# Part of a table gather moved from GpSimd's indirect DMAs to SyncE's single-row DMAs

**Profile.** The page is one execution under the profiler, slowest core; times in us unless marked ns, Lnnn a source line. Parts: engine busy times, 40 slices in busy tenths (PEclk is TensorE's granted clock), DMA queues, the critical chain, the costliest instruction groups (busy, mean ns, idle before and its releaser), DMA issues. The chain is left out here.

```text
span 10574.2 us, 147419 instructions
## 1 busy us (share of the span) xinstructions
PE 8004.0 (76%) x39744; PEld 6199.8 (59%) x39744; DVE 5639.8 (53%) x35342; ACT 5376.5 (51%) x16589; POOL 7843.6 (74%) x8211
## 2 busy tenths in 40 slices
PE   5777777777777777777777777777777777777777
PEld 3555655566556556555565565565655655655555
DVE  5545545555555455555554554555555645545542
ACT  3455555555555555555555455555555554555553
POOL 5777777777777777777777777777777777777773
PEclk7888888888888888888888888888888887888887
DMA  3333333333333333333333333333333333333331
GB/s 110 106 106 106 105 106 106 105 106 105 105 106 105 106 106 105 106 106 105 106 105 106 105 105 106 106 105 106 105 105 106 105 106 106 105 106 106 105 106 47
DMA packets 431000, 1102.58 MB, mean 104 GB/s; under 512 B 135360, under 2 KB 168128, under 8 KB 430336
## 3 DMA queue, kind: packets, MB, share of 16 engines
q0 software_dynamic: 393216, 1074.27, 35.3%
q1 hardware_dynamic: 37312, 24.28, 0.8%
HBM read 1093.81 MB, written 4.19 MB: 104 GB/s over the span
## 5 line engine op out<-in xcount | busy, mean ns | idle before, releaser
L381 POOL DMA_INDIRECT ring<-table,idx_g x7656 | 7330.1, 957 | 2359.4 <-issue 2295.1
L447 PE MATMUL G<-ring,diag 128*128 128x256 f32 x16384 | 4921.9, 454 | 1570.2 <-DMA ring<-table,idx_g 1109.5
L447 PEld LDWEIGHTS G<-ring,diag 128*128 128x128 f32 x16384 | 3552.3, 226 | 2635.2 <-DMA ring<-table,idx_g 1360.5
L759 ACT ACTIVATE diag<-ident,w_g 128x128 f32<-128x128 f32 x8192 | 2586.2, 390 | 1032.8 <-PE G L447 1028.2
L1056 DVE SCALAR_TENSOR_TENSOR junk<-iota,posf,ci 128x54 f32<-128x54 f32 x7680 | 1557.4, 269 | 11.2
L1056 DVE DVE_READ_ACCUMULATOR junk<-iota,posf,ci 128x1 f32 x7680 | 607.6, 79 | 0.0
L1272 DVE COPY idx_g<-idx_a 128x128 uint32<-128x128 uint32 x64 | 15.8, 246 | 1105.9 <-issue 1059.2
L381 POOL DMA_INDIRECT ring<-table,idx_l x512 | 485.3, 948 | 156.1 <-issue 138.8
L973 DVE FIND_INDEX8 topi<-top,sims 128x8 uint32<-128x128 f32 x2048 | 554.6, 281 | 0.0
L970 DVE MAX8 top<-sims 128x8 f32<-128x128 f32 x2048 | 483.8, 276 | 8.6 <-ACT sims L705 6.2
L775 ACT ACTIVATE catt<-catt,cnm 128x128 f32<-128x128 f32 x1024 | 394.8, 387 | 180.6 <-DVE cnm L1139 178.6
(11 more groups left out here) (250 smaller groups left out, 11638.0 us busy)
## 6 DMA issues: line engine op xcount, KB each, us to landing
ring<-table,idx_g POOLq DMA_INDIRECT x7656
ring<-table,idx_l POOLq DMA_INDIRECT x512
params_sb<-params SPq DMA_DIRECT2D x1, 6010.0 KB, 17.7
ax<-x SPq DMA_DIRECT2D x64, 64.0 KB, 2.7
aadj<-adj SPq DMA_DIRECT2D x64, 64.0 KB, 2.6
cadj<-adj SPq DMA_DIRECT2D x64, 64.0 KB
out<-dres SPq DMA_DIRECT2D x64, 64.0 KB
ring<-factors SPq DMA_DIRECT2D x1, 1024.0 KB, 8.0
```

Source lines behind the costliest of these rows:

```text
L381: pool.indirect_dma_start(out=m.ring[:, n % RING, k, :], out_offset=None, in_=dram["table"], in_offset=bass.IndirectOffsetOnAxis(ap=column ...
L447: last = pe.matmul(m.G0[:, 0:ROW], m.diag[:, groups_before(h, r) % DIAGS, k, :], m.ring[:, n % RING, k, :], start=(r == 0 and k == 0), sto ...
L759: last = act.activation(m.diag[:, before % DIAGS, k, :], m.ident[:, :], ACT.Copy, scale=m.w_g[:, at:at + 1])
```

**Starting point.**

- time, median of 3: 10550.07 us (10545.92 to 10552.24)
- the profiled execution: 10576.1 us, span 10574.2 us
- mean granted TensorE clock: 0.847 of full speed
- busy PE / PEld / DVE / ACT / POOL: 76 / 59 / 53 / 51 / 74 % of the span
- GpSimd's gathers (line 381): 7656 of 957 ns and, of the carried groups, 512 of 948 ns
- SyncE's waits for the stored output to land: 131.9 us in 62 waits

**Reference program.**

```python
def _L0_ffn_ref(x, Wq_pk, pk_keys, Wq, keys_table, values_table, Wo):
    ...
    kv_scores, indices = _pk(x, Wq_pk, pk_keys)          # [64, 128, 8, 16] each
    offsets = jnp.arange(HEADS, dtype=indices.dtype) * NUM_KV
    ind = indices + offsets[None, None, :, None]
    k = jnp.einsum('bnhk,bnhkd->bnhd', kv_scores, keys_table[ind])
    v = jnp.einsum('bnhk,bnhkd->bnhd', kv_scores, values_table[ind])
    sim = jnp.einsum('bihd,bjhd->bhij', q, k)
    ...                                                  # causal softmax, times v
    return out @ Wo

x = x + _L0_gnn_ref(_layernorm(x, axis=-1), adj, ...)
x = x + _L0_ffn_ref(_layernorm(x, axis=-1), ...)
x = x + _L1_gnn_ref(_layernorm(x, axis=-1), adj, ...)
x = x + _L1_ffn_ref(_layernorm(x, axis=-1), ...)
return x
```

**Change tried.** The last three columns of the last head (BY_ROW = 3) leave the ring and go to a tile of their own, `rows`. Two of them, and the upper 64 tokens of the first, are fetched by SyncE: at the start of the turn TensorE transposes the three columns of indices, VectorE multiplies them by the bytes of a row and makes integers of them, and SyncE reads them, 32 to a batch, into registers and issues one DMA of 1 KB for each, 320 in a turn. SyncE starts with them once the carried groups of the turn before have been summed (they read the same tile), then stores the output and waits for its rows at the end of the turn. The lower 64 tokens of the first of the three columns come by one GpSimd gather of 64 partitions. So GpSimd issues 125 gathers of 128 rows and one of 64 rows in a turn, where it issued 128. CARRIED goes from 2 to 3, and the semaphore counts follow.

```diff
--- before.py
+++ after.py
@@ -27,6 +27,7 @@
 F32 = mybir.dt.float32
 I32 = mybir.dt.int32
 U32 = mybir.dt.uint32
+U8 = mybir.dt.uint8
 ALU = mybir.AluOpType
 ACT = mybir.ActivationFunctionType
 AX = mybir.AxisListType
@@ -65,13 +66,17 @@
 G_LAG = 3
 SLOTS = 2 * HEADS * GROUPS
 EARLY = 6
-CARRIED = 2
+CARRIED = 3
 IN_TURN = HEADS * GROUPS - CARRIED
 DIAGS, DIAG_AHEAD = 4, 6
 JUNK = 4
 FOLD_KEYS, FOLD = 6, 14
 FINAL, FINAL_SLOTS = 36, 5
 VECTOR_HEADS = ()
+BY_ROW = 3
+SHARED = 64
+LOAD = 32
+ROW_BYTES = 4 * ROW
 
 
 PARAMS = [
@@ -115,6 +120,7 @@
 SIGNALS = """
 cols_in keys_in load_done const_done fold_row fold_mm fold_keys fold_out
 vector_steps scalar_steps
+row_ps row_idx row_in
 early_idx hand_idx hand_w hand_h2T hand_kv
 a_x_in a_adj_in a_var a_rstd a_h a_hT_ps a_hTa a_scores a_alpha a_p a_pT_ps a_pT a_o a_h2
 a_h2T_ps a_h2T a_sim_ps a_sims a_wdiff a_wexp
@@ -185,6 +191,8 @@
     m.idx_a = sb("idx_a", [128, HEADS * TOPK], U32)
     m.idx_g = sb("idx_g", [128, HEADS * TOPK], U32)
     m.idx_l = sb("idx_l", [128, CARRIED * GROUP], U32)
+    m.row_idx = sb("row_idx", [BY_ROW, 128], U32)
+    m.rows = sb("rows", [128, BY_ROW, ROW])
     m.w_a = sb("w_a", [128, HEADS * TOPK])
     m.w_g = sb("w_g", [128, HEADS * TOPK])
     m.kv_g = sb("kv_g", [128, HEADS, ROW])
@@ -349,8 +357,10 @@
     def gathered_by(graph, n):
 
 
-        per_turn = HEADS * GROUPS // RING
-        return (graph * per_turn + n // RING + 1) * (16 * GROUP)
+        short = BY_ROW - 1 if n % RING == RING - 1 else 0
+        per_turn = HEADS * TOPK // RING - short
+        so_far = (n // RING + 1) * GROUP - (short if n == HEADS * GROUPS - 1 else 0)
+        return (graph * per_turn + so_far) * 16
 
 
     c_at = {(9 * k) // 4: k for k in range(26)}
@@ -368,19 +378,48 @@
                 sp.dma_start(m.factors[:, KEY_COLS:], dram["factors"][:, KEY_COLS:]).then_inc(s["load_done"], 16)
             if do_c:
                 sp.dma_start(m.cadj[:, :], dram["adj"][c]).then_inc(s["c_adj_in"], 16)
+
+            def fetch_rows(column, part):
+
+                tokens = slice(part * LOAD, (part + 1) * LOAD)
+                _, found = nc.values_load_multi_w_load_instructions(
+                    m.row_idx[column:column + 1, tokens], engines=[mybir.EngineType.SP],
+                    min_val=0, max_val=(HEADS * NK_HEAD - 1) * ROW_BYTES, skip_runtime_bounds_check_because="two key numbers and a head number")
+                for j, at in enumerate(found):
+                    token = part * LOAD + j
+                    sp.dma_start(m.rows[token:token + 1, column, :].bitcast(U8),
+                                 dram["table_bytes"][:, bass.ds(at, ROW_BYTES)])\
+                        .then_inc(s["row_in"], 16)
+
+            if do_g:
+                sp.wait_ge(s["row_idx"], 1)
+                if do_c:
+                    sp.wait_ge(s["g_carried"], CARRIED)
+                for column in range(BY_ROW):
+                    for part in range(SHARED // LOAD if column == 0 else 0, 128 // LOAD):
+                        fetch_rows(column, part)
             if do_d:
                 sp.wait_ge(s["d_out"], 1)
                 sp.dma_start(dram["out"][d], m.dout[:, :]).then_inc(s["d_stored"], 16)
                 sp.wait_ge(s["d_stored"], 16)
+            if do_g:
+                sp.wait_ge(s["row_in"], 16 * (128 * BY_ROW - SHARED))
 
         @block.gpsimd
         def _(pool):
             def gather(n, columns):
 
-                for k in range(GROUP):
+                for k in range(GROUP - (BY_ROW if n == HEADS * GROUPS - 1 else 0)):
                     pool.indirect_dma_start(
                         out=m.ring[:, n % RING, k, :], out_offset=None, in_=dram["table"],
                         in_offset=bass.IndirectOffsetOnAxis(ap=columns[:, k:k + 1], axis=0),
+                    ).then_inc(s["gathered"][n % RING], 16)
+                if n == HEADS * GROUPS - 1:
+
+                    k = GROUP - BY_ROW
+                    pool.indirect_dma_start(
+                        out=m.rows[0:SHARED, 0, :], out_offset=None, in_=dram["table"],
+                        in_offset=bass.IndirectOffsetOnAxis(ap=columns[0:SHARED, k:k + 1], axis=0),
                     ).then_inc(s["gathered"][n % RING], 16)
 
             if fold:
@@ -444,8 +483,10 @@
             def sum_group(h, r, n):
 
                 for k in range(GROUP):
+                    at = k - (GROUP - BY_ROW)
+                    by_row = n == HEADS * GROUPS - 1 and at >= 0
                     last = pe.matmul(m.G0[:, 0:ROW], m.diag[:, groups_before(h, r) % DIAGS, k, :],
-                                     m.ring[:, n % RING, k, :],
+                                     m.rows[:, at, :] if by_row else m.ring[:, n % RING, k, :],
                                      start=(r == 0 and k == 0), stop=(r == GROUPS - 1 and k == GROUP - 1))
                 return last
 
@@ -656,6 +697,9 @@
                                          start=(q == 0), stop=(q == KC - 1))
                     last.then_inc(s["d_f_ps"], 1)
 
+            if do_g:
+                transpose(m.A0[0:BY_ROW, 0:128], m.chosen[:, HEADS - 1, TOPK - BY_ROW:], 128)\
+                    .then_inc(s["row_ps"], 1)
             if do_c:
 
                 for n in range(IN_TURN, HEADS * GROUPS):
@@ -1278,6 +1322,9 @@
                 dve.wait_ge(s["hand_h2T"], 1)
             if do_g:
                 step(dve.tensor_copy(m.hand_g[:, :, :], m.hand_a[:, :, :]))
+            if do_g:
+                dve.wait_ge(s["row_ps"], 1)
+                dve.tensor_scalar(m.row_idx[:, :], m.A0[0:BY_ROW, 0:128], float(ROW_BYTES), None, ALU.mult).then_inc(s["row_idx"], 1)
             for slot in range(SLOTS):
                 if do_a:
                     stage_a(slot)
@@ -1296,7 +1343,8 @@
 
 
 def two_layers(nc, x, adj, table, params, factors, out, graphs=B):
-    dram = {"x": x, "adj": adj, "table": table, "params": params, "factors": factors, "out": out}
+    dram = {"x": x, "adj": adj, "table": table, "params": params, "factors": factors, "out": out,
+            "table_bytes": table.rearrange("r c -> (r c)").unsqueeze(0).bitcast(U8)}
     with ExitStack() as ctx:
         m = lay_out_memory(nc, ctx)
         s = {name: ctx.enter_context(nc.semaphore(name)) for name in SIGNALS}
```

**Effect.** The kernel now needs 1.7% less time.

| kernel | time, us (lowest to highest of four runs) | ratio to the kernel before (95% interval) |
|---|---|---|
| before | 10549.02 (10545.92 to 10552.24) | |
| changed | 10370.44 (10368.94 to 10371.82) | 0.9831 (0.9814 to 0.9848) |

178.6 us less, 2.79 us for each of the 64 turns that gather. The profiled execution has a span of 10369.3 us (10574.2 before) at a mean granted clock of 0.861 (0.847).

What follows compares the result with a forecast made beforehand. GpSimd's gather issue was taken as the bound: two whole gathers (2.5 us) and a half one (up to 0.63 us) less a turn save 160 to 200 us in 64 turns, giving 10380 us, range 10340 to 10680.

Steps and rivals of the forecast that it cites:

- What bounds the kernel: GpSimd's issue of gathers, one every 1.25 us without waits; two whole gathers less are worth 2.5 us a turn.
- The half gather: The gather cut to 64 rows on GpSimd: saves between nothing and 0.63 us a turn.
- the third carried group adds nothing to GpSimd's chain: At the turn's end, carrying a third group lies beside GpSimd's chain and adds nothing; only 0.20 us is added there.
- SyncE fits, narrowly: SyncE's 320 rows at 0.40 to 0.44 us each fit the 145 us left of a 157.5 us turn.
- The way to the other side: SyncE at 0.50 us a row needs 160 us, making the turn 172 us and the kernel 11330 us; slower 0.30.

**Why the prediction was right, and where it was not.**

The forecast was 10380 us, between 10340 and 10680; the kernel took 10370.44 us.

**What bounds the kernel: right, and the main cause of the gain.** GpSimd issues gathers back to back, 0.947 us and 0.30 us of issue each, and a turn lasts as long as its issues. A gather brings one column of rows, four make a group, and a carried group is one that TensorE sums only in the next turn. Leaving out two of 128 gathers a turn, with three groups carried and with nothing at all fetched in their place, took 10364.38 us; the same kernel with all gathers took 10521.84 us. So 128 issues less are worth 157.5 us, 1.23 us each (156 us when each of the two is set against the kernel before on its own chip), where the forecast put 2.5 us on two (160 us in 64 turns). With SyncE fetching the rows it is 10370.44 us, not told apart: the rows lie beside the path. So some 157 us of the 178.6 us gained are these issues; the rest is the third carried group's (below).

**The half gather: the size was off.** It was put between nothing and 0.63 us a turn. It takes 0.905 us where a whole one takes 0.947: 0.04 us, 2.7 us in 64 turns. Gathering that column whole by GpSimd took 10362.16 us, no slower. Its price hardly depends on whether it brings 64 rows or 128.

**That the third carried group adds nothing to GpSimd's chain: wrong.** This step failed. One turn's end was read, 0.20 us of extra wait, and taken for a constant; in all, the kernel before waited 38.1 us in 42 such waits, about 25 us more than plain issue. Carrying a third group alone took the kernel from 10545.57 to 10521.84 us. And with the rows moved it is no side matter: the changed kernel with two groups carried took 10486.63 us, 116 us more, which leaves 59 us of the gain (10545.57 to 10486.63). What the forecast overlooked is what hides the hand-over between turns. TensorE's last group of the turn, the barrier and VectorE's copy of the indices for the next gathers take 8.4 to 8.9 us in the three turn ends read, and GpSimd's gathers left at that point must last as long. They lasted 8.18 us before. Removing two whole gathers from the end of the turn shortens just this remainder, to 5.58 us in the turn shown; the third group, 5 us of issues more, brings it to 10.63 us. That the total came so close is luck in part: a term sized too high (the half gather, up to 40 us and in truth 2.7 us) was made good by one left out (24 us). As the forecast gave the third group no effect, it would have named the same time for the change without it, which took 10486.63 us.

The Trainium skill, "Perfetto Trace Analysis", section "DMA Instruction — SWDGE (GPSIMD)", describes the sequencer as pushing such a DMA into a wait queue and going on, while two DSPs generate its descriptors. The trace of the changed kernel agrees: GpSimd's sequencer passed the barrier of all engines at 5134.2 us, ScalarE began the next turn at 5134.60 us, and GpSimd still began gathers of the old turn at 5134.96, 5136.22, 5137.47 and 5138.72 us.

**SyncE fits, narrowly: right, but the numbers in it were not.** A row was put at 0.40 to 0.44 us and took 0.388 us; the start was put 9.25 us into the turn and was at 8.47 us. In both lies a load that the forecast gave no price: reading 32 addresses out of SBUF into registers takes SyncE 2.12 us, ten times a turn. The carried groups were summed 6.24 us into the turn (at 5143.38 us), and the first of these loads, 2.05 us, filled the time from there to the first row. In the changed kernel the rows end 25.6 us ahead of the next turn. But the store and the barrier behind the rows, put at 3 us, took 6.67 us where SyncE ended the turn. With that much taken off, some 19 us are left, an estimate, less than the 25 us of 64 rows more.

**The way to the other side: the mechanism is real, the row price for it was not.** At 0.50 us a row SyncE was to end each turn, for 11330 us. With all 384 rows by SyncE, at the same 0.389 us a row, it does: a turn of 163.63 us and 10721.63 us in all, 1.78% slower than before. So halving the gather of the shared column does not pay by itself (42 ns). What decides the sign is that GpSimd gathers at least half of that column: this keeps 64 rows, 25 us, off SyncE.

**What to carry to other kernels.**

Where an engine is bound by the number of its issues, count issues and not rows: half a gather took 96% of the time of a whole one, and the work moved to an idle queue was free until that queue, its start and its tail filled the turn. Before removing work from the end of a turn, ask what it was hiding: here the last gathers covered the barrier and the copy of the next indices, and without another group carried over it 116 of the 179 us gained would have been lost there. Read a wait at a loop's boundary by its sum over all turns, not from one turn.

**What was not expected of the hardware.**

- An indirect DMA of 64 rows took 0.905 us of GpSimd, one of 128 rows 0.947 us.
- SyncE issued a DMA of one row of 1 KB in 0.225 us, where its DMAs of 128 rows of 512 B took 0.33 to 0.51 us in the turn shown; with the address from a register loaded out of SBUF it kept up 0.388 us a row through 320 rows and 0.389 us through 384. Loading 32 such addresses took it 2.12 us.
- GpSimd's sequencer passed a barrier (5134.2 us) with four of its gathers still to begin. The kernel asks for no drain of GpSimd ahead of its barriers, and the trace has none, so here a barrier does not mean that its queue is empty.
- VectorE's first copy of a turn began 2.6 to 3.0 us after ScalarE's first instruction behind the same barrier, in four turn ends of four kernels (2.82 us before, 3.00 us changed, 3.02 us with two groups carried, 2.63 us with all rows by SyncE). In the changed kernel VectorE's branch back to the loop's start begins at 5134.4 us and no instruction of it is recorded from there to the copy at 5137.60 us. What it waits for no run shows; it is a third of the hand-over.
